# Gate weights' low parts on GpSimd, another bank for x and the cell, round 7 reordered, x in 112 rows

**Profile.** One profiled execution on the slowest core, in us unless ns is written; L12 is line 12 of the kernel. 1 busy time (PEld: TensorE's weight loads), 2 busy tenths in 40 slices (PEclk: granted clock), 3 DMA queues, 4 the chain that ended last, 5 costly groups with the idle time before them and its releaser, 6 DMA issues.

```text
span 289.8 us, 5125 instructions; the slowest of 8 cores (284.9 to 289.8 us)
## 1 busy us (share of the span) xinstructions
PE 268.8 (93%) x1904; PEld 204.6 (71%) x1904; DVE 189.0 (65%) x437; ACT 144.5 (50%) x349; POOL 64.7 (22%) x77
## 2 busy tenths in 40 slices
PE   6789999879999999999999999979878988999996
PEld 2457777668778888877877978747754655777774
DVE  1758688847786965976784773586544465976740
ACT  1464767634546465363564463546432352846430
POOL 0191572200610510240270050066050200000000
PEclk9999999999999999999999999997978999999999
DMA  6998991010001001000000000057050067383200
GB/s 106 286 256 256 304 311 50 2 51 0 2 0 53 1 15 39 2 1 2 0 0 3 3 0 2 0 163 271 2 217 0 2 210 300 92 290 126 75 0 14
DMA packets 6300, 25.43 MB, mean 88 GB/s; under 512 B 1068, under 2 KB 1596, under 8 KB 4996
## 3 DMA queue, kind: packets, MB, share of 16 engines
q1 hardware_dynamic: 6276, 25.11, 27.7%
HBM read 25.01 MB, written 0.10 MB: 87 GB/s over the span
## 4 chain that ended last, share of the span: by engine, by line
PE 55%; DVE 18%; issue 13%; ACT 7%; POOL 3%; DMA 2%; POOLq 0%; SPq 0%; DVEq 0%; ACTq 0%
PE bank L537 10%; PE bank L539 9%; PE bank L538 9%; PE bank L885 5%; PE bank L560 5%; PE bank L576 4%; ACT P L939 4%; DVE nmax L1190 3%; PE bank L548 3%; DMA ident<-in_ident_in 2%; DVE kT0L L1154 2%; ACT kT0H L919 2%; DVE XN L1150 1%; PE bank L582 1%; DVE PT L1196 1%
## 5 line engine op out<-in xcount | busy, mean ns | idle before, releaser
L939 ACT ACTIVATE P<-bank,nmax 100x361 f32<-100x361 f32 x64 | 35.4, 559 | 46.0 <-DVE nmax L1190 46.0
L396 POOL TENSOR_TENSOR RS<-MV,nhalf 100x1 f32<-100x1 f32 x18 | 11.0, 612 | 155.5 <-DVE MV L1143 113.2
L1190 DVE TENSOR_REDUCE nmax<-bank 100x1 f32<-100x361 f32 x64 | 30.9, 524 | 2.1 <-PE bank L576 2.0
L1154 DVE TENSOR_TENSOR kT0L<-bank,kT0H 128x362 fp32r<-128x362 f32 x32 | 17.1, 533 | 19.8 <-ACT kT0H L919 19.8
L1196 DVE COPY PT<-bank 128x300 f32<-128x300 f32 x32 | 14.8, 464 | 22.0 <-PE bank L548 21.8
L1277 DVE TENSOR_TENSOR wL<-w_raw,wH 128x1024 fp32r<-128x1024 f32 x18 | 21.5, 1221 | 10.0 <-ACT wH L919 8.2
L548 PE MATMUL bank<-ident,P 100*128 100x100 f32 x192 | 22.9, 252 | 0.9 <-ACT P L939 0.7
L537 PE MATMUL bank<-WgH,xcH 128*100 128x512 f32 (+1 forms) x56 | 20.1, 359 | 2.7 <-issue 1.7
L548 PEld LDWEIGHTS bank<-ident,P 100*128 100x128 f32 x192 | 18.9, 140 | 4.2 <-ACT P L939 2.3
L560 PE MATMUL bank<-PT,v 128*64 128x100 f32 (+1 forms) x384 | 18.4, 251 | 1.3 <-DVE PT L1196 1.3
L539 PE MATMUL bank<-WgH,xcL 128*100 128x512 f32 (+1 forms) x56 | 19.5, 348 | 0.0
(11 more groups left out here) (243 smaller groups left out, 700.5 us busy)
## 6 DMA issues: line engine op xcount, KB each, us to landing
w_raw<-in_wmoe SPq DMA_DIRECT2D x5, 1536.0 KB, 9.0
w_raw<-in_wmoe SPq DMA_DIRECT2D x4, 1024.0 KB, 8.8
cT<-in_ctx_t SPq DMA_DIRECT2D x8, 362.0 KB, 8.0
w_raw<-in_wmoe SPq DMA_DIRECT2D x4, 512.0 KB, 3.9
w_raw<-in_w SPq DMA_DIRECT2D x6, 256.0 KB, 8.0
Wg_raw<-in_wgate SPq DMA_DIRECT2D x1, 1536.0 KB, 14.2
Wlat<-in_wlat SPq DMA_DIRECT2D x1, 768.0 KB, 10.2
X<-in_x SPq DMA_DIRECT2D x1, 600.0 KB
```

What stands on the lines that cost most here:

```text
L939: act.activation(P[:, g % 3, 0:L], SBANK[g % AHEAD][0:S, 0:L], ACT.Exp, bias=nmax[:, g:g + 1], accum_out=esum[:, g:g + 1]).then_inc(expd, 1)
L1154: return dve.tensor_tensor(dst, src, hi.bitcast(F), ALU.subtract)
L1190: dve.tensor_reduce(nmax[:, g:g + 1], SBANK[g % AHEAD][0:S, 0:L], AX.X, ALU.max, negate=True).then_inc(maxed, 1)
```

**Old kernel.**

| what | value |
|---|---|
| time, median of 3 runs | 290.43 us (289.79 to 290.93) |
| time of the profiled execution | 291.58 us |
| its span, slowest core (core 4) | 289.8 us; all cores 284.9 to 289.8 |
| mean granted TensorE clock, by core 0 to 7 | 0.994, 0.994, 0.988, 0.994, 0.982, 0.994, 1.0, 0.988 |
| busy share: TensorE, VectorE, ScalarE, GpSimd | 93%, 65%, 50%, 22% |
| TensorE busy in 26 to 64 us | 33.99 of 38.00 us |
| TensorE busy in 64 to 190 us | 124.60 of 126.00 us |
| TensorE busy in 190 to 216 us, its granted clock | 21.74 of 26.00 us, 0.88 |

**Reference program.**

```python
# L0 attention, then L0 "ffn": a recurrence over the first axis (8 steps)
x = x + tanh(g_xattn[0]) * L0_xattn(layernorm(x), ctx_768)      # 8 heads of 64, 361 context rows
def step(c, xt):                                               # xt = layernorm(x)[t], 100 x 256
    ft = sigmoid(xt @ wf.T + c @ uf.T + bf)
    it = sigmoid(xt @ wi.T + c @ ui.T + bi)
    gt = tanh(xt @ wc.T + c @ uc.T + bc)
    return ft * c + it * gt
c_final = scan(step, broadcast(in_c), layernorm(x))
x = x + tanh(g_ffn[0]) * tanh(layernorm(x) @ wo.T + c_final @ uo.T + bo)
# L1: attention with ctx_768, then experts
```

**Change tried.** Six things are changed.

1. The low parts of the first two blocks of the gate weights (those over x) are computed by GpSimd in round 1 and not by VectorE; those over the cell stay with VectorE.
2. The job `xc` has bank 7 to itself and takes no turn in the ring, so the ring's turns fall on other jobs.
3. Round 7: the context key product `kv` 2 goes from after the scores of the second quarter to after those of the third, ahead of `gfi`; the new cell and the standardised x of the second quarter come ahead of that quarter's other VectorE side jobs; the first two expert low parts both come in the third quarter.
4. Two products whose result nobody reads are put into bank 7 ahead of the last turn of x.
5. x is loaded in 112 rows (12 of zeros at the end), and the identity has a semaphore of its own, which TensorE alone waits for.
6. The bias of row 1 is added one quarter later.

```diff
--- before.py
+++ after.py
@@ -1,3 +1,5 @@
+import itertools
+
 import concourse.bass as bass
 from concourse import mybir
 from contextlib import ExitStack
@@ -5,6 +7,7 @@
 NCORES = 8
 NB = 8
 S = 100
+SP = 112
 D = 256
 KD = D // 128
 C = 192
@@ -43,9 +46,10 @@
 
 
 
-    def __init__(self, first, ring, last, seq):
-
-        self.banks = first + [ring[n % len(ring)] for n in range(len(seq) - len(first) - len(last))] + last
+    def __init__(self, first, ring, last, seq, apart):
+
+        turns = itertools.cycle(ring)
+        self.banks = first + [apart[key[0]] if key[0] in apart else next(turns) for key, _ in seq[len(first):len(seq) - len(last)]] + last
         self.at, self.count, self.high = {}, {}, {}
         self.left = []
         self.total = {"act": 0, "dve": 0}
@@ -106,7 +110,8 @@
         bob = sb("bob", [S, 2, D])
 
 
-        X = sb("X", [S, NB, D])
+        Xrows = sb("X", [SP, NB, D])
+        X = Xrows[0:S, :, :]
         Xo = sb("Xo", [S, D])
         XN0 = sb("XN0", [S, 2, D])
         XN1 = sb("XN1", [S, 2, D])
@@ -229,7 +234,7 @@
 
             return w_raw[SLOT[g]][:, p * PART:(p + 1) * PART]
 
-        names = ["ld_x", "ld_xrest", "ld_small", "ld_wv", "ld_wo", "ld_ctok", "ld_l1", "ld_wf", "ld_mask", "stored",
+        names = ["ld_x", "ld_ident", "ld_xrest", "ld_small", "ld_wv", "ld_wo", "ld_ctok", "ld_l1", "ld_wf", "ld_mask", "stored",
                  "init",
                  "link",
                  "plink",
@@ -244,7 +249,7 @@
                  "logd", "lsub", "lexp", "w_done",
                  "w_high", "w_low", "gate_d", "up_d", "sild", "hidd", "htd", "ht_a", "downd", "summed"]
         sems = {n: sem(n) for n in names}
-        (ld_x, ld_xrest, ld_small, ld_wv, ld_wo, ld_ctok, ld_l1, ld_wf, ld_mask, stored, init, link, plink,
+        (ld_x, ld_ident, ld_xrest, ld_small, ld_wv, ld_wo, ld_ctok, ld_l1, ld_wf, ld_mask, stored, init, link, plink,
          tanh_g, whi, zeroed, wg_raw, wg_high, wg_split, wo_raw, k_split, q_split, wv_split, wo_split, ct_high, ct_split, st0, rs0, xn0, st1, rs1, xn1, j1, e1a, e1v, h1,
          scored, maxed, expd, ptd, pt_a, pt_v, pvd, recd, normed, oth, otl, celld, cell_t, cell_e, own_x, own_t, cst, crs, cnd, kss, knd, mask_set,
          hx_done, thd, st2, rs2, z2d, ztd, zt_a, zt_v, qkd, vd, sqd, qss, rqd, qknd, qtd, vcd, vc_a, vc_v, qktd, qt_a, kt_a, v_a,
@@ -275,13 +280,13 @@
                 second[0].append(first[2].pop(0))
                 first[2].append(second[1].pop())
             if b == NB - 1:
-                first[2], second[2] = [("xc", b - 1)], [("gfi", b - 1)]
+                first[2], second[2] = [("xc", b - 1)], [("kv", 2), ("gfi", b - 1)]
                 first[3], second[3] = [("gc", b - 1), ("ot", b)], []
             keys = [key for key in (second if place else first)[c] if 0 <= key[1] < NB and (key[0] not in ("xt", "q") or key[1] % 2 == 0)]
             if place == 1 and c < LT and b == 5:
                 keys.append(("ct", c))
             if place == 1 and b == NB - 1:
-                keys += [[("kv", 0)], [("kv", 1), ("kv", 2)], [], []][c]
+                keys += [[("kv", 0)], [("kv", 1)], [], []][c]
             return keys
 
         BEFORE0 = [("xt", 0), ("k", 0, 0), ("q", 0, 0)]
@@ -296,7 +301,7 @@
             return "act" if key[0] in ("ot", "gfi", "gc", "kv", "kt", "xo") else "both"
 
         J1 = Jobs([bank[i] for i in (4, 5, 0, 1, 6)], [bank[1], bank[6], bank[0]], [bank[i] for i in (1, 3, 2, 6, 0, 1, 4, 5, 3)],
-                  [(key, left_by(key)) for key in BEFORE0 + FIRST0 + [k for p in range(HEADS0 // 2) for i in range(2) for k in around0(p, i)] + AFTER0])
+                  [(key, left_by(key)) for key in BEFORE0 + FIRST0 + [k for p in range(HEADS0 // 2) for i in range(2) for k in around0(p, i)] + AFTER0], {"xc": bank[7]})
         SBANK = [bank[2], bank[3]]
         AHEAD = len(SBANK)
 
@@ -327,8 +332,8 @@
                 sp.wait_ge(downd, g - 4)
                 sp.dma_start(part(g, 2), wmoe[g, :, 2 * PART:3 * PART]).then_inc(ld_wd[g - 5], 16)
 
-            sp.dma_start(X[:, 0:2, :], chunks(x[:, 0:2 * D], 2)).then_inc(ld_x, 16)
-            sp.dma_start(ident[:, :], ident_in).then_inc(ld_x, 16)
+            sp.dma_start(Xrows[:, 0:2, :], chunks(x[:, 0:2 * D], 2)).then_inc(ld_x, 16)
+            sp.dma_start(ident[:, :], ident_in).then_inc(ld_ident, 16)
             load_ct(0)
             load_half(raw_k, 0, 0, ld_wk)
             load_half(raw_q, 2, 0, ld_wq)
@@ -341,7 +346,7 @@
             sp.dma_start(bob[:, 0, :], rows[0:D].partition_broadcast(S)).then_inc(ld_small, 16)
             sp.dma_start(bob[:, 1, :], rows[2 * D:3 * D].partition_broadcast(S)).then_inc(ld_small, 16)
             sp.dma_start(cell2[:, :], rows[D:2 * D].partition_broadcast(S)).then_inc(ld_small, 16)
-            sp.dma_start(X[:, 2:NB, :], chunks(x[:, 2 * D:NB * D], NB - 2)).then_inc(ld_xrest, 16)
+            sp.dma_start(Xrows[:, 2:NB, :], chunks(x[:, 2 * D:NB * D], NB - 2)).then_inc(ld_xrest, 16)
 
             load_ct(2)
             sp.dma_start(Wg_raw[:, :, :], chunks(wgate, 2 * KD)).then_inc(ld_wf, 16)
@@ -490,6 +495,10 @@
                     choose_t(b - 1)
                 if ahead and b:
                     power0(b + 3)
+                if b == 1:
+                    for k in range(KD):
+                        pool.wait_ge(wg_high, k + 3)
+                        pool.tensor_tensor(Wg[1][:, k, :], Wg_raw[:, k, :], Wg[0][:, k, :].bitcast(F), ALU.subtract).then_inc(wg_split, 1)
                 if b == 5:
 
                     pool.wait_ge(ld_mask, 32)
@@ -610,7 +619,7 @@
                 dst = J1.bank(key)
                 if name == "xt":
                     if b == 0:
-                        pe.wait_ge(ld_x, 32)
+                        pe.wait_ge(ld_ident, 16)
                     pe.wait_ge(xn0, b + 2)
                     for k in range(KD):
                         for i in range(2):
@@ -732,11 +741,12 @@
                     half_gates("gfi", range(KD, 2 * KD), "cl", True)
                 if key == ("x1", NB - 1):
                     half_gates("gc", range(KD, 2 * KD), "cl", True)
+                    pe.wait_ge(wo_raw, KD)
+                    keep_warm(2, bank[7])
                 beside(key)
 
 
             hx = bank[2][0:S, 0:D]
-            pe.wait_ge(wo_raw, KD)
             emptied(("xo", NB - 1))
             for k in range(KD):
                 pe.matmul(hx, xo_cT[:, k, :], WFO[:, k, :], start=k == 0, stop=False)
@@ -1276,7 +1286,7 @@
                 dve.wait_ge(w_high, n + 1)
                 dve.tensor_tensor(wL[n % HALVES][:, :, :], chunks(part(g, p), KD), wH[n % HALVES][:, :, :].bitcast(F), ALU.subtract).then_inc(w_low, 1)
 
-            dve.wait_ge(ld_x, 32)
+            dve.wait_ge(ld_x, 16)
             for b in range(2):
                 stats(X[:, b, :], 0, b, st0)
             for b in range(2):
@@ -1317,6 +1327,9 @@
                     maximum(2 * p + 3)
                 if c == 1 and b:
                     stats(X[:, b - 1, :], 1, b - 1, st1)
+                if c == 1 and b == NB - 1:
+                    new_cell(NB - 3)
+                    x1_norm(NB - 2)
                 if p == 0:
 
                     dve.wait_ge(tanh_g, 1)
@@ -1326,10 +1339,10 @@
                     own_result(dve.tensor_scalar(bob[:, 0, :], bob[:, 0, :], gains[0:S, 0:1], None, ALU.mult))
                 for i, key in enumerate(around0(p, 1)):
                     beside(key)
-                    if c == 1 and b and i == 0:
+                    if c == 1 and 0 < b < NB - 1 and i == 0:
                         x1_norm(b - 1)
-                if b == 1 and c in (0, 2):
-                    put_bias(c // 2)
+                if c == 0 and b == 1:
+                    put_bias(0)
                 if c == 0 and b == 3:
 
                     dve.wait_ge(ld_ctok, 16)
@@ -1361,6 +1374,7 @@
                         standardise_next(n)
                         put_bias(n)
                 if c == 3 and b == 1:
+                    put_bias(1)
                     put_bias(2)
                 if c == 1 and b == 2:
                     put_bias(3)
@@ -1370,12 +1384,9 @@
                     standardise_next(3)
                 if p in (4, 5):
                     gates_low(p - 2, p - 3)
-                if p in (6, 7):
-                    gates_low(p - 6, p - 3)
-                if c == 1 and b == NB - 1:
-                    new_cell(NB - 3)
-                if b == NB - 1 and c in (1, 2):
-                    weights_low(c - 1)
+                if b == NB - 1 and c == 2:
+                    weights_low(0)
+                    weights_low(1)
 
             normalise(NB - 1)
             for key in AFTER0:
@@ -1539,7 +1550,7 @@
     (gate_last, gate_x), (out_last, out_x) = over_x("fic"), over_x("o")
 
     shared = {
-        "x": a["x"].transpose(1, 0, 2).reshape(S, NB * D),
+        "x": np.pad(a["x"].transpose(1, 0, 2).reshape(S, NB * D), ((0, SP - S), (0, 0))),
```

**Estimate beforehand.** TensorE was taken to set the pace, with gains only where it waits: the start, the end of round 1 and round 7. 3.0 + 0.8 + 0.5 + 0.3 = 4.6 us, from 290.4 to 285.8 us, range 283.2 to 288.6.

**Outcome.** The edit saved 1.1% of the run time.

| | before | after |
|---|---|---|
| time, median of 8 runs each | 290.34 us (289.79 to 292.89) | 287.24 us (285.83 to 289.43) |
| ratio | | 0.9893, 95% interval 0.9851 to 0.9934 |
| profiled execution: its time, its span | 291.58, 289.8 us | 288.32, 286.5 us |

The account below looks back on a forecast made before the run.

Parts of the forecast that it names:

- Main cause: Round 1: moving two gate-weight low parts from VectorE to idle GpSimd removes waits of 1.28 and 1.70 us, 2.98 us.
- Round 7: Round 7: a context product put between covers the gates' 1.02 us wait for low parts of x and cell; 0.8 us.
- The clock: Round 7 gate products and after the 1.83 us wait: less idling and two fill products partly avoid half clock; 0.5 us.
- The start: At the start: VectorE no longer waits for the identity, and x alone releases it a little earlier; 0.3 us.

**Why the prediction was right in its main term and missed in three others.**

The measured 287.24 us lies in the range of 283.2 to 288.6 us, but 1.4 us above the 285.8 us that were given. The gain was 3.1 us where 4.6 were forecast. That the total comes this near is partly luck: a step that was to bring 0.8 us cost 1.2, and a part of the change that was given nothing brought about as much.

**Main cause: VectorE's queue became shorter in round 1, because two low parts of the gate weights went to GpSimd (a hit, with one thing overlooked).** The step said that the copy ahead of the values (a 1.28 us wait) and the last low part (a 1.70 us wait) stood in VectorE's queue and held TensorE up, 2.98 us in all, and that an idle GpSimd would be done in time. With that part of the change alone (and a bias addition one quarter later, which belongs to it) the kernel took 288.18 us (ratio 0.9893, interval 0.9837 to 0.9948), and the stretch from the first scores to the first gates product was 41.58 us instead of 44.68: 3.10 us. GpSimd took 3.62 us for both, where 3.96 was expected from two subtractions of the same size. What the step overlooked is the bias of row 1, whose addition stood in the same queue ahead of that copy. It took 0.45 us there, so an estimate from the rows gives it 0.4 of the 3.1 us and the low parts 2.7; no run took the two apart. Nothing was lost behind it: the rounds that follow kept their length to within 0.1 us, where TensorE was idle for 1.4 of 126 us.

**Round 7 (the step that failed).** The forecast took 0.8 us of gain: the 1.02 us wait of the gates for the low parts of x and cell is covered by a context product. The covering worked, yet the stretch from the turn of x in round 6 to the last one grew from 39.99 to 40.87 us, although the new bank for x and the cell had shortened it by 0.35 us: the new order costs 1.22 us. With round 7 put back in the old order, and all else as changed, this stretch took 39.65 us and the kernel 285.98 us (ratio 0.9822 to the kernel before, interval 0.9761 to 0.9884). The stretch is what shows it; the time alone doesn't, since a kernel with nothing of round 7 put back took 285.88 us. What was overlooked is the other end of the same moves. VectorE does both expert low parts (2.37 us) in the third quarter, then the copy, the reciprocal and the spread of the inverted sums, and TensorE waits 2.10 us for these. The standardised x came late as well: TensorE waited 0.84 us for it in a new place. With the two low parts in different quarters the wait for the sums was 1.5 us and the stretch 0.96 us shorter. The other 0.26 us belong to the moved context product and the earlier cell and x; that the product, whose sums of squares reach VectorE later, is behind them is read from the trace and not shown by a run. The old order had no wait for the sums on a core with an undisturbed clock.

**The new bank for x and the cell (a term that was missing).** The forecast gave it nothing. Added to round 1's part, it shortened rounds 2 to 6 from 109.50 to 108.69 us and the stretch to round 7 by another 0.34 us, together 1.15 us. In rounds 2 and 4 a key product had waited 0.46 us for VectorE to empty its bank; with `xc` (the turns of x and the cell) out of the ring of banks it comes 0.67 us sooner, of which the values' product gives 0.3 back in a wait for a copy by ScalarE. The same product came sooner in round 6, and round 5 won 0.1 us. The trace of the kernel before has the waits of rounds 2 and 4 and one of 0.28 us in round 5, so a good part could have been priced.

**The clock (right behind the last turn of x, wrong in the gates of round 7).** The forecast took 0.5 us for fewer clock drops, in two places: the gate products of round 7, priced at 1.6 us, and the products behind the 1.83 us wait. The first was read from one core: only cores 4 and 7 of the kernel before had it, and it cost them 0.9 us (18.8 instead of 17.9 us from the turn of x in round 7 to the last one), since a wait of 0.76 us that the others have later was swallowed. It wasn't avoided but moved: in the kernel after, on three cores the values' product right behind the new 2.10 us wait took 3.5 to 3.8 us instead of 2.3, and round 7 became 0.7 to 0.9 us longer.

The second place was right. In the closing stretch of the first layer seven of eight cores ran at a lower granted clock before (0.89 over a stretch of 16 us around it on cores 0 to 3 and 5), which made it 4.34 us at the median and 3.03 us on the one undisturbed core; after, all eight took 3.03 us. That is 1.3 us on a typical core, and 0.35 us of it come back in the next stretch (7.01 us before, 7.36 after). Either of two edits takes the drop away. The fill products are two products ahead of the last turn of x whose result nobody reads. Without them, but with the new order of round 7, seven of eight cores stayed at 3.0 us; with them and the old order all eight did; with neither, seven of eight fell back, to 4.42 us at the median. Over all profiled executions the clock fell in this stretch on 26 of 32 cores of kernels with neither, on 1 of 8 with the order alone, on none of 32 with the fill products. Why another order alone does it, while TensorE still waits the same 1.83 us, stays open. By the Trainium skill ("TensorE: Matmul & The Clock Gate", part 1 on the clock gate) the low clock is the default and activity releases it; by that rule the products of the closing stretch slow down because of the waits before them, and filling one wait keeps the clock up. The trace agrees for the fill products: 0.63 us per product (1.2 GHz) after waits of 1.83 and 0.52 us, 0.39 us (2.4 GHz) with the first one filled. The kernel with the new order alone doesn't fit so simply: both waits stood there, and seven of eight cores kept 0.39 us.

**The start (a miss of 0.3 us, nothing found).** The first scores came at 15.00 us on the median core, with the old start put back at 14.80 us. The start of VectorE's first statistics, which wait for the loads, differs more between executions and cores (3.6 to 8.4 us) than between the kernels, and the first key product waits for the key weights in either case.

**The sum again, on the median core:** 3.1 for round 1, 1.15 for the bank and 1.3 for the closing clock, less 1.2 for round 7 and 0.35 us that come back directly behind the closing stretch: 3.9 us. The slowest core gained less, 3.1 us. In the profiled execution it is core 2, whose granted clock was 0.57 from 12 to 20 us, so that its first scores came at 17.58 us and not at 15, and which is one of the three that lost time in round 7; a drop of this kind was on 5 of 40 cores with the new start and on 2 of 32 with the old one, which doesn't tell them apart. The closing drop hit seven of eight cores before, so taking it away moves the typical core more surely than the worst one, which is picked by rarer drops elsewhere (three cores still lost 0.7 to 0.9 us in round 7, two before).

**What to carry to other kernels.**

When work moves from a full queue to an idle engine, price it as the waits that stand directly behind it in the old queue: here 1.28 + 1.70 us were forecast and 3.10 came. Look for everything that leaves the queue: a bias addition had its share in this. When work moves within a queue, look at what stands behind its new place as well as its old one: filling a 1.02 us wait opened one of 2.10 us a quarter later. A time that is the maximum over eight cores with clock drops that come on some cores and not on others is noisy (285.83 to 289.43 us in eight executions of one kernel); the distances between the same products on each core, within 0.1 us in undisturbed stretches, show effects of a few tenths without more runs.

**What the hardware showed that was not expected.**

- The clock fell after waits that are short beside the stretch: 1.83 and 0.52 us of idle, with 0.36 us of work in between, made products of 512 columns go from 0.39 to 0.63 us on 26 of 32 cores. Waits alone don't decide it, as with another order of round 7 the same two left seven of eight cores at 0.39 us. Two fill products of 0.94 us each, in a wait that was there anyway, kept all 32 cores seen at full clock in this stretch and cost no measurable time (19.42 us of round 7 without them, 19.41 with them).
- VectorE and GpSimd can slow each other. In round 7 of the kernel after, GpSimd's small power operation took 3.15 us beside 2.37 us of VectorE's low parts, against 2.30 us before, beside 1.23 us of them. VectorE's last updates of the cell took up to twice as long beside GpSimd's scaling of the context keys (`w_raw<-w_raw,rk`) as without it. The timeline of the kernel after, core 4, VectorE and GpSimd:

```profile
185.68 0.42 DVE L1268 SCALAR_TENSOR_TENSOR kept<-gate_fi,cell 100x256 f32<-100x256 f32 x1
...
197.84 0.84 DVE L1268 SCALAR_TENSOR_TENSOR kept<-gate_fi,cell 100x256 f32<-100x256 f32 x1
...
193.71 3.15 POOL L401 TENSOR_TENSOR rk<-ssk,nhalf 128x12 f32<-128x12 f32 x1 [3.36 <-DVE ssk L1365]
196.93 2.97 POOL L516 TENSOR_TENSOR w_raw<-w_raw,rk 128x256 f32<-128x256 f32 x3
```

and of the kernel before, same core, where GpSimd was done before the cell update began:

```profile
202.96 0.42 DVE L1258 SCALAR_TENSOR_TENSOR kept<-gate_fi,cell 100x256 f32<-100x256 f32 x1
...
197.28 2.30 POOL L396 TENSOR_TENSOR rk<-ssk,nhalf 128x12 f32<-128x12 f32 x1 [1.35 <-DVE ssk L1352]
199.66 1.75 POOL L507 TENSOR_TENSOR w_raw<-w_raw,rk 128x256 f32<-128x256 f32 x3
```

The Trainium skill ("SBUF — State Buffer", section "SBUF: two separate sides") says that a VectorE operation with two inputs in SBUF and a GpSimd operation that reads SBUF lock each other out of a shared pair of ports for a whole instruction. The rows agree in part: the same update took 0.42 us with GpSimd idle and 0.84 us beside its scaling, and the scaling took 2.97 instead of 1.75 us. But not every overlap costs: the two updates behind the one at 185.68 us also took 0.42 us, beside short GpSimd operations. The two subtractions on GpSimd in round 1 are no test of it: in their 3.62 us VectorE had no operation that read two tensors from SBUF.
